# Attention units in pairs, another order of query weights and output tiles, in a two-layer cross-attention kernel

**Trace summary.** How to read it: one execution, slowest core, us unless ns; L and a number is a source line. 1 busy time by engine, 2 the same in 40 slices (tenths; PEclk the granted TensorE clock), 3 DMA queues, 4 the chain that set the end, 5 groups by cost and what they waited for, 6 DMA issues and landing times.

```text
span 651.6 us, 9813 instructions
## 1 busy us (share of the span) xinstructions
PE 627.9 (96%) x3116; PEld 509.3 (78%) x3116; DVE 424.3 (65%) x928; ACT 339.4 (52%) x700; POOL 294.6 (45%) x260
## 2 busy tenths in 40 slices
PE   6989999999999899999999999999999999999997
PEld 5766888788888667887887887888788788788774
DVE  5883707686768386477378468458548648737855
ACT  3465323333333387377368448538528737735831
POOL 2430102212125097278268358448629727824800
PEclk9999999999999989999999999999999999999999
DMA  8303001322200300110110102012011011001201
GB/s 306 114 1 130 1 1 65 130 74 87 93 4 1 127 4 1 65 64 0 64 36 30 58 7 64 0 64 64 0 64 64 0 64 64 0 0 44 55 0 66
DMA packets 22220, 33.84 MB, mean 52 GB/s; under 512 B 5824, under 2 KB 6000, under 8 KB 22200
## 3 DMA queue, kind: packets, MB, share of 16 engines
q1 hardware_dynamic: 22192, 33.59, 15.4%
q10 hardware_dynamic: 8, 0.00, 0.0%
HBM read 32.53 MB, written 1.05 MB: 52 GB/s over the span
## 4 chain that ended last, share of the span: by engine, by line
PE 65%; issue 15%; DVE 8%; ACT 6%; POOL 5%; DMA 1%; POOLq 0%; DVEq 0%; ACTq 0%
PE bank L317 18%; PE bank L319 18%; PE bank L318 18%; PE bank L775 6%; POOL prob L462 3%; POOL wq_lo L453 2%; ACT prob L1157 2%; ACT probT_hi L1166 1%; ACT wo_hi L1136 1%; PE bank L588 1%; DVE o_lo L1563 1%; DVE probT_lo L1552 1%; DVE neg_max L1540 1%; DVE stats L1277 1%; POOL x L496 1%
## 5 line engine op out<-in xcount | busy, mean ns | idle before, releaser
L462 POOL TENSOR_TENSOR prob<-prob,exp_inv 128x512 f32<-128x512 f32 x128 | 133.3, 1042 | 93.9 <-DVE exp_inv L1547 93.3
L1157 ACT ACTIVATE prob<-bank,neg_bias 128x512 f32<-128x512 f32 x128 | 88.8, 694 | 70.6 <-DVE neg_bias L1542 69.9
L1552 DVE TENSOR_TENSOR probT_lo<-bank,probT_hi 128x512 fp32r<-128x512 f32 x128 | 87.8, 686 | 18.9 <-ACT probT_hi L1166 16.7
L1540 DVE TENSOR_REDUCE neg_max<-bank 128x1 f32<-128x512 f32 x128 | 87.6, 685 | 2.3
L1166 ACT CAST probT_hi<-bank 128x512 fp32r<-128x512 f32 x128 | 75.1, 587 | 17.6 <-PE bank L775 15.3
L775 PEld LDWEIGHTS bank<-ident,prob 128*128 128x128 f32 x512 | 63.1, 140 | 25.0 <-POOL prob L462 9.0
L775 PE MATMUL bank<-ident,prob 128*128 128x128 f32 x512 | 77.7, 274 | 4.9 <-POOL prob L462 4.0
L317 PE MATMUL bank<-probT_hi,v_hi 128*128 128x512 f32 x128 | 57.7, 451 | 3.2 <-DVE probT_lo L1552 3.2
L1534 DVE SCALAR_TENSOR_TENSOR q_lo<-bank,bias_q,q_hi 128x512 fp32r<-128x512 f32 x32 | 24.0, 751 | 54.0 <-ACT q_hi L1142 54.0
L1142 ACT ACTIVATE q_hi<-bank,bias_q 128x512 fp32r<-128x512 f32 x32 | 22.1, 689 | 60.6 <-PE bank L319 48.9
L442 POOL TENSOR_TENSOR w_lo<-w_raw,w_hi 128x1024 fp32r<-128x1024 f32 x7 | 16.7, 2390 | 81.4 <-ACT w_hi L1102 81.4
(11 more groups left out here) (199 smaller groups left out, 1413.1 us busy)
## 6 DMA issues: line engine op xcount, KB each, us to landing
wq_raw<-in_L_xattn_Wq_dram SPq DMA_DIRECT2D x32, 256.0 KB, 3.2
wo_raw<-in_L_xattn_Wo_dram SPq DMA_DIRECT2D x32, 256.0 KB, 3.3
w_raw<-in_L_ffn_w_dram SPq DMA_DIRECT2D x7, 512.0 KB, 3.3
w_raw<-in_L_ffn_w2t_dram SPq DMA_DIRECT2D x7, 512.0 KB, 3.2
wk_raw<-in_L_xattn_Wkv_dram SPq DMA_DIRECT2D x2, 1024.0 KB, 8.9
ctx_raw<-in_ctx_dram SPq DMA_DIRECT2D x2, 512.0 KB, 5.2
wv_raw<-in_L_xattn_Wkv_dram SPq DMA_DIRECT2D x4, 256.0 KB, 5.4
x<-in_x_dram SPq DMA_DIRECT2D x2, 512.0 KB, 8.2
```

What stands on the lines that cost most here:

```text
L462: nc.gpsimd.tensor_tensor(prob[:, u % 4, :], prob[:, u % 4, :], exp_inv[:, u:u + 1].to_broadcast([P, CTX]), ALU.mult).then_inc(prob_made, 1)
L1157: nc.scalar.activation(prob[:, u % 4, :], s_bank(u), ACT.Exp, bias=neg_bias[:, u:u + 1], scale=SCALE, accum_out=exp_sum[:, u:u + 1]).then_ ...
L1540: nc.vector.tensor_reduce(neg_max[:, u:u + 1], s_bank(u), AX_X, ALU.max, negate=True).then_inc(nb_made, 1)
L1552: nc.vector.tensor_tensor(probT[quad % 2][1][:, :, j * P:(j + 1) * P], bank[2 + u % 2][:, :].rearrange("p (m n) -> p m n", m=MT), probT[qu ...
```

**Timings so far.**

- time, median of 3 runs: 655.74 us (653.92 to 655.85)
- the profiled execution: 653.54 us, span 651.6 us
- TensorE matmuls busy: 627.9 us (96%), 3116 instructions
- VectorE busy: 424.3 us (65%)
- ScalarE busy: 339.4 us (52%)
- GpSimd busy: 294.6 us (45%)
- chain that ended last: PE 65%, issue 15%, DVE 8%, ACT 6%, POOL 5%
- mean of one: normalise (POOL), exponential (ACT): 1042 ns, 694 ns
- mean of one: high part (ACT), low part and row maximum (DVE): 587 ns, 686 ns and 685 ns

**Reference program.**

```python
x = x + quantised_matmul(layernorm(x), ctx)            # first layer, attention part
x = x + sparse_ffn(layernorm(x))                       # first layer, feed-forward part
# second layer, the part that the change touches: B = 2, L = 256, Lk = 512, HID = 512
# NHEAD = 32 heads in NKV = 8 groups of G = 4, HDIM = 128
q = (layernorm(x) @ Wq + bq).reshape(B, L, NKV, G, HDIM)
k, v = split(ctx @ Wkv + bkv)                          # (B, Lk, NKV, HDIM) each
scores = einsum("blkgd,bmkd->bkglm", q, k) * scale
attn = softmax(scores)
o = einsum("bkglm,bmkd->blkgd", attn, v).reshape(B, L, NHEAD * HDIM)
x = x + o @ Wo + bo
x = x + top1_expert_lora(layernorm(x))                 # second layer, feed-forward part
```

**Change tried.** TensorE takes the units two by two: the transposes of units 2p - 4 and 2p - 3, the scores of units 2p and 2p + 1, then two `mm3` of values or output; VectorE and ScalarE follow in pairs. A group begins with the scores of its four first units between output tiles 1, 2 and 3 of the group before, and tile 0 comes last, among its first pairs. The next group's query weights are rounded among a group's first four exponentials, the output weights in pairs 4 to 7. In group 0 four exponentials come ahead of the next query weights, which are rounded in pairs 3 to 6, and the table of the exponential is loaded earlier by an activation of one unread element. In the last group the output tiles 0 and 1 stand later against the value products, and tile 0 waits for its weights one part at a time. The work is the same.

```diff
-HIGH_WQ, LOW_WQ = (0, 2, 4, 6), (1, 3, 5, 7)
-HIGH_WO, LOW_WO = (9, 11, 13, 15), (10, 12, 14, 15)
-HIGH_WO_LAST, LOW_WO_LAST = (8, 9, 10, 12), (9, 10, 12, 13)
+LOW_WQ = (0, 0, 1, 1)
+HIGH_WO, LOW_WO = (4, 5, 6, 7), (9, 11, 13, 15)
+HIGH_WQ_FIRST, LOW_WQ_FIRST = (3, 4, 5, 6), (7, 9, 11, 12)
+HIGH_WO_FIRST, LOW_WO_FIRST = (7, 7, 8, 8), (13, 14, 15, 15)
+HIGH_WO_LAST, LOW_WO_LAST = (4, 5, 6, 6), (9, 11, 13, 13)
+OUT_ORDER = (1, 2, 3, 0)
...
-            def group(g, last):
-                n_out = (4 if last else 8) + 8 * g
+            def group(g, first, last):
+                low_wq = LOW_WQ_FIRST if first else LOW_WQ
+                low_wo = LOW_WO_FIRST if first else LOW_WO_LAST if last else LOW_WO
                 for u in range(UNITS):
                     normalise(g, u)
                     for i in range(KD):
-                        if not last and u == LOW_WQ[i]:
+                        if not last and u == low_wq[i]:
                             query_low(4 + 8 * g, i)
-                        if u == (LOW_WO_LAST if last else LOW_WO)[i]:
-                            out_low(n_out, i)
+                    for j in range(G):
+                        if u == low_wo[j]:
+                            out_low((4 if last else 8) + 8 * g, j)
                 if not last:
                     for b in range(BATCH):
                         keys_low(g, b)
             for i in range(KD):
                 query_low(0, i)
             pool.wait_ge(ld_bo, 16)
+            pool.wait_ge(xn_made, 3 * TT)
             for t in range(TT):
-                pool.wait_ge(xn_made, 2 * TT + t + 1)
                 nc.gpsimd.tensor_tensor(x[:, t, :], x[:, t, :], bo_row[:, :], ALU.add).then_inc(bo_added, 1)
-            with pool.Fori(0, NKV - 1) as g:
-                group(g, False)
-            group(NKV - 1, True)
+            group(0, True, False)
+            with pool.Fori(1, NKV - 1) as g:
+                group(g, False, False)
+            group(NKV - 1, False, True)
...
-                    pe.wait_ge(wo_added, 4 * g + 2 + u)
+                    pe.wait_ge(wo_added, 4 * g + OUT_ORDER.index(1 + u) + 1)
...
+            def output_bank(g, t):
+                if t == 1:
+                    pe.wait_ge(pT_lo, UNITS * g + 15)
+                elif t == 0:
+                    pe.wait_ge(o_lo, 4 * g + 3)
+                else:
+                    pe.wait_ge(pT_lo, UNITS * g + 16)
+                    pe.wait_ge(o_lo, 4 * g + 4)
             def output(g, t, last):
                 if last:
                     pe.wait_ge(o_lo, 4 * g + (2 if t < 2 else 4))
                     pe.wait_ge(exp_made, UNITS * g + 13 + t)
-                elif t == 1:
-                    pe.wait_ge(pT_lo, UNITS * g + 15)
                 else:
-                    pe.wait_ge(o_lo, 4 * g + (3 if t == 0 else 4))
+                    output_bank(g, t)
                 for j in range(G):
                     output_part(g, t, j, last)
             def output_part(g, t, j, last):
+                if last and t == 0:
+                    pe.wait_ge(w_lo, 8 * NKV - G + j + 1)
...
+            def pair(g, p):
+                for u in (2 * p - 4, 2 * p - 3):
+                    transpose_p(g, u)
+                for u in (2 * p, 2 * p + 1):
+                    scores(g, u)
             def group_head(g):
+                pe.wait_ge(ks_lo, 2 * g)
+                scores(g, 0)
+                output(g - 1, 1, False)
+                scores(g, 1)
+                output(g - 1, 2, False)
+                scores(g, 2)
+                scores(g, 3)
+                output(g - 1, 3, False)
                 pe.wait_ge(vs_lo, 2 * g)
-                for u in range(2, 7):
-                    scores(g, u)
-                    if u >= 3:
-                        transpose_p(g, u - 3)
-                        output_part(g - 1, 3, u - 3, False)
+                output_bank(g - 1, 0)
+                for p in (2, 3):
+                    pair(g, p)
+                    for j in (2 * p - 4, 2 * p - 3):
+                        output_part(g - 1, 0, j, False)
             def first_group_head():
                 project_q(0, 0)
                 pe.wait_ge(kv_low, KV_SPLIT)
                 scores(0, 0)
                 project_q(0, 2)
-                scores(0, 1)
-                scores(0, 2)
+                for u in range(1, 4):
+                    scores(0, u)
                 project_q(0, 3)
-                scores(0, 3)
-                transpose_p(0, 0)
-                for u in range(4, 7):
-                    scores(0, u)
-                    transpose_p(0, u - 3)
+                pair(0, 2)
+                pair(0, 3)
             def group_rest(g, last):
-                for u in range(7, UNITS):
-                    scores(g, u)
-                    transpose_p(g, u - 3)
-                    values(g, (u - 7) // 4, (u - 7) % 4)
+                for p in range(4, PAIRS):
+                    pair(g, p)
+                    for m in range(2):
+                        values(g, (p - 4) // 2, 2 * (p % 2) + m)
+                transpose_p(g, 12)
+                transpose_p(g, 13)
+                values(g, 2, 0)
+                values(g, 2, 1)
                 if not last:
                     next_q(g, 0)
-                transpose_p(g, 13)
-                values(g, 2, 1)
+                transpose_p(g, 14)
+                transpose_p(g, 15)
+                if not last:
+                    next_q(g, 1)
+                values(g, 2, 2)
+                values(g, 2, 3)
                 if last:
-                    pe.wait_ge(w_lo, 8 * NKV)
                     output(g, 0, True)
                 else:
-                    next_q(g, 1)
-                transpose_p(g, 14)
-                values(g, 2, 2)
-                values(g, 2, 3)
-                if not last:
                     next_q(g, 2)
-                transpose_p(g, 15)
-                if last:
-                    output(g, 1, True)
-                else:
                     next_q(g, 3)
                 for m in range(MT):
                     values(g, 3, m)
                 if last:
+                    output(g, 1, True)
                     last_weights()
                     output(g, 2, True)
                     output(g, 3, True)
                 else:
                     pe.wait_ge(w_lo, 12 + 8 * g)
-                    output(g, 0, False)
-                    pe.wait_ge(ks_lo, 2 * (g + 1))
-                    scores(g + 1, 0)
-                    output(g, 1, False)
-                    scores(g + 1, 1)
-                    output(g, 2, False)
...
+            def first_exponentials(g, last):
+                for u in range(4):
+                    exponentials(g, u)
+                    if not last and u < 2:
+                        if u == 0:
+                            act.wait_ge(q_made, 4 * g + 4)
+                        query_weight_high(g + 1, 2 * u)
+                        query_weight_high(g + 1, 2 * u + 1)
+            def group(g, first, last):
+                high_wo = HIGH_WO_FIRST if first else HIGH_WO_LAST if last else HIGH_WO
+                for p in range(2, PAIRS + 1):
+                    p_high(g, 2 * p - 4)
+                    if p > 2:
+                        exponentials(g, 2 * p - 1)
+                    p_high(g, 2 * p - 3)
+                    if p == 6:
                         o_high(g, 0)
-                    if u >= 3:
-                        p_high(g, u - 3)
-                    if u >= 1:
-                        exponentials(g, u)
+                    if p < PAIRS:
+                        exponentials(g, 2 * p)
                     for i in range(KD):
-                        if not last and u == HIGH_WQ[i]:
-                            if i == 0:
-                                act.wait_ge(q_made, 4 * g + 4)
+                        if first and p == HIGH_WQ_FIRST[i]:
                             query_weight_high(g + 1, i)
-                        if u == (HIGH_WO_LAST if last else HIGH_WO)[i]:
-                            out_weight_high(g, i)
+                    for j in range(G):
+                        if p == high_wo[j]:
+                            out_weight_high(g, j)
                 o_high(g, 1)
                 if not last:
                     q_high(g + 1, 0)
-                p_high(g, 13)
+                p_high(g, 14)
+                p_high(g, 15)
                 if not last:
                     keys_high(g, 0)
                     q_high(g + 1, 1)
-                p_high(g, 14)
-                if not last:
                     keys_high(g, 1)
                 o_high(g, 2)
                 if not last:
                     q_high(g + 1, 2)
-                p_high(g, 15)
-                if not last:
                     q_high(g + 1, 3)
                     values_high(g, 0)
                 else:
                 o_high(g, 3)
                 if not last:
                     values_high(g, 1)
```

(122 more changed lines are left out.)

**After the run.** Run time went down by 1.2%.

The changed kernel took 646.48 us (median of 4 runs, 645.47 to 648.92) beside 654.83 us of the kernel before in the same comparison: a ratio of 0.9876, 95% interval 0.985 to 0.9903, so 1.2% less, or 8.1 us. In profiled executions the span went from 651.6 to 644.3 us, 7.3 us less.

A forecast was written before the change was run, and what follows sets the result against it. The prediction took TensorE, busy 96% of the span, as the bound. It summed 2.5 + 4.8 + 4 - 2 = 9.3 us saved, from 655.74 to 646.4 us, range 642 to 652.

The forecast's parts named there:

- Group 0, forecast at 4 us: Group 0: four exponentials go ahead of the query weights, ending TensorE's 3.75 us idle; net 4 us gained after new short waits.
- The short waits for VectorE's low parts: Group 0, first pairs: VectorE's and ScalarE's latency stays, expected to bring 2 to 3 us of new short waits.
- The wait of the value product for VectorE's half of unit 11: First value product after unit 12's scores: 0.69 us of waiting goes in each of seven groups, 4.8 us gained.
- The joined transposes: TensorE's transposes of two units in one run: 0.04 us saved for each of 64 joined runs, 2.5 us.
- The last group, forecast at minus 2 us: Last group: output tile 1 moves 2.7 us later, the square root hangs on it, output tiles 2 and 3 start later; 2 us lost.
- The forecast's rival: Pairs' maxima, exponentials and normalisations overlap worse; some 56 pairs wait 0.3 us each, 17 us lost, 663 us; slower given 0.05.
- The estimate that ScalarE, VectorE and GpSimd each need less than a pair's time of TensorE's: Per pair: ScalarE about 3.4 us, VectorE 3.0, GpSimd 3.3, for 3.6 of TensorE's, so pairs should run without waits.

**Why the prediction was right, and where a term missed.**

The forecast was 646.4 us in a range of 642 to 652; the changed kernel took 646.48. The direction and the range held; the terms did so less well.

**Main cause.** The change removes no work. It takes idle time from TensorE, which is busy 96% of the span, in two places. First, at the start of group 0 ScalarE no longer stands at the transfer of the next group's query weights with the exponentials behind it: group 0 became 5.0 us shorter by the traces, and with this order undone in the changed kernel (the first of these weights and the high part of the last queries ahead of the exponentials of units 1 to 3) it took 653.65 us in place of 646.48, with a 5.13 us wait of TensorE and a granted clock of 0.52 behind it. Second, each later group became 1.31 us shorter (52.1 to 50.80 us), 7.85 us over six groups. Of the 1.31 us, 0.71 are a wait of the value product that an edit without pairs removes as well, 0.17 are the joined transposes, and the rest was read from the traces only. Of these 12.8 us, 5.5 were lost again in the last group.

**Group 0, forecast at 4 us.** This was right in mechanism. By the traces the stretch gave 4.99 us, and 0.71 + 0.17 us of it belong to the next two terms, so about 4.1 us, an estimate. The short waits for VectorE's low parts that the forecast expected in exchange did come (0.17, 0.76 and 0.46 us of idle time), but they are 1.4 us together and not the 2 to 3 that it expected. An early load of the exponential's table is part of the change, and the profile before shows such a load of 1.28 us ahead of the first exponential. The Trainium skill, page "ScalarE: Activation LUTs", section "What ACT_TABLE_LOAD costs", gives about 1283 ns for the load itself; by that the trace agrees. The early load did not bring the gain by itself: with the table early but the weights first, all of it was gone. What the load is worth beside the new order was not measured.

**The wait of the value product for VectorE's half of unit 11, forecast at 4.8 us (0.69 us in each of seven groups).** Right in mechanism: with this one value product moved behind a projection in the kernel before, and nothing else, each of groups 1 to 6 fell by 0.71 us, and the kernel took 4.0 us less. In group 0 the wait went too, but a longer stretch of slow matmuls behind another wait hid it in that profile (55.36 us beside 55.39), so 4.3 us show in the trace and 5.0 are an estimate for seven groups.

**The joined transposes, forecast at 2.5 us.** Putting the transposes of two units in one run was to save 0.04 us for each of 64 joins, a figure worked out from no row. The mechanism was right, its size was off. With the transposes apart and the rest of the change kept, a group took 50.97 us in place of 50.80, 0.17 us for eight joins, so 0.02 us for a join and 1.4 us in all, not 0.04 and 2.5. Sixteen transposes in one run take 1.91 us and four take 0.60, so 0.11 us for each further one, and the trace starts their weight loads 0.11 us apart too. The Trainium skill, page "TensorE: Matmul & The Clock Gate", section "LDWEIGHTS (loading the stationary operand)", puts a weight load at its columns divided by 1.2, in ns; an estimate by it is 107 ns for 128 columns. The distance of 0.11 us agrees with it, but the trace shows a single one of these loads with 0.14 us, so the loads overlap. Whether the weight loads set the pace of such a run, and leave little for a join to save, no run tested.

**What the sum left out.** 1.31 us per group is more than 0.71 + 0.17. Another 0.43 us per group, 2.6 us over six groups, came from smaller waits of the old order. One of them is in the old timeline at the transposes of unit 2:

```profile
333.40 1.29 POOL L453 TENSOR_TENSOR wq_lo<-wq_raw,wq_hi 128x512 fp32r<-128x512 f32 x1
334.64 2.12 POOL L462 TENSOR_TENSOR prob<-prob,exp_inv 128x512 f32<-128x512 f32 x2
...
335.23 0.40 PE L319 MATMUL bank<-k_hi,q_lo 128*128 128x512 f32 x1
335.74 0.66 PE L775 MATMUL bank<-ident,prob 128*128 128x128 f32 x4
```

They start 0.51 us after the matmul ahead of them, where 0.23 is usual, and GpSimd came to the normalisation of unit 2 only after a part of the query weights (333.40 to 334.64). The change does that rounding among the first scores. That this removes the 0.28 us is read from the two traces; no run undid it alone. The rest of 0.15 us was not assigned.

**The last group, forecast at minus 2 us.** This is the term that failed. Most of the chain was named: tile 1 later, the square root hanging on it, the output tiles 2 and 3 later in turn. But the forecast put the last o and the router weights' copies ahead of the square root in ScalarE's order, and they stand behind it (618.14 the root, 618.25 o, 618.82 the first copies); that is why TensorE waits 2.40 us for a copy. And the 2 us came from no row. The last group lost 5.5 us. With tile 1 alone put back ahead of the last value products, the kernel took 643.4 us, 4.5 us less by the ratios, and 5.0 us less by the traces: 2.1 us of wait and 2.9 us of slow matmuls. The forecast left out two things. After the wait TensorE's granted clock fell, in the profile of the changed kernel to 0.52 over 7 us, which made twelve matmuls take 5.00 us in place of 2.72; with the transposes of a pair apart, the same wait was followed by no fall in the one execution profiled, and the last group took 72.9 us in place of 75.63. And in the last group two parts of the output weights stand ahead of the normalisation of units 14 and 15 on GpSimd, for which TensorE waits 1.44 us. With tile 1 early that wait stays, and the last group takes 70.6 us beside 70.14 of the kernel before. So the wait seems to eat what the last group gained from its other order, but no run took it away alone.

**Why it did not end slower.** The forecast's rival was that the two units of a pair overlap worse, each pair waits 0.3 us, and the kernel ends at 663 us. The rival's waits did not come: the profile lists no wait of TensorE in groups 1 to 6 after the change, and the six groups have the same length to 0.01 us. The estimate that ScalarE, VectorE and GpSimd each need less than a pair's time of TensorE's was borne out here.

That the time came out within 0.1 us is luck. The forecast took 9.3 us off 655.74 us; the kernel before took 654.83 us in the comparison, so the change gave 8.1 us by the ratio, and 7.3 us from trace to trace. By the traces 2.6 us of gain were not seen, the transposes of groups 0 to 6 gave 1.2 us and not 2.5, and 3.5 us of loss were not seen. These misses cancel in part.

**What to carry to other kernels.**

Where TensorE is near 100% busy, take the length of one repeated stretch from the starts of the same instruction (here 52.1 us), and explain its excess over the steady pace gap by gap: waits of 0.7 us and less in each group, which the list of waits shows in part only (3.2 us for a wait that cost 0.7 us seven times), made over half of what was gained before the last group. Look for the single edit first: moving one waiting product brought 4.0 us, where the new order of everything brought 8.1. A step that can stall on a transfer goes behind the work that the busy engine will soon need, in the order of the engine that does both. When an order is changed for the steady stretch, check the last stretch by itself, and price an idle gap there with the clock behind it, not with its length alone.

**What the runs showed of the hardware.**

The clock behind an idle gap is not settled by the gap. The same 2.40 us wait was followed by a granted clock of 0.52, close to 1.2 GHz, for 7 us in one profile, by a shorter slow stretch where the query weights were put first in group 0 (the same twelve matmuls in 4.10 us, 629.62 to 633.72), and by 1.00, 2.4 GHz, where the transposes of a pair were kept apart. The first two have the same code in the last group. The Trainium skill, page "TensorE: Matmul & The Clock Gate", section "Part 1: The HAM clock gate", says that the monitor's window runs freely and that the point of a change depends on where in it the work lands. These runs fit that, but none of them tests it. The price of this gap was then a spread: 2.1 us without the fall, 5.0 us with the longest one.
